# Nineteen filling products on TensorE before and among the first score maxima of an attention and gated-recurrence kernel

## The chip, the cores and the metric

The kernel runs on all 8 cores of one Trainium2 chip. Each core works on 2 of the 16 sequences (called 0 and 1 below), and no core waits for another. The metric is the device time of one execution in microseconds: the time of the slowest core, with what lies around its span. Over three runs the kernel took 120.65 us (median; 120.61 to 120.95).

The engines of a core are TensorE (PE in the profile: matrix products, its weight loads are PEld), VectorE (DVE), ScalarE (ACT), GpSimdE (POOL) and SyncE (SP, which here only issues DMAs). Each has its own instruction stream and takes it in the order written; streams meet at semaphores alone. TensorE's clock has two levels, 1.2 and 2.4 GHz; the profile writes the granted clock as 0.50 and 1.00.

## The reference, cut to what matters

Two residual blocks follow each other: an attention and a gated mixture of 16 exponential moving averages. In short (b is a sequence, h one of 16 heads of 16 channels, 256 rows of 256 channels):

```python
# block 0: attention; seq1 = x, seq2 = side input
query = seq2 + b_self
key   = concat([seq1 + b_prev, seq2 + b_self]); value = concat([seq1, seq2])
q, k, v = query @ Wq + bq, key @ Wk + bk, value @ Wv + bv          # 16 heads
score_prev = q . k[:l1] * SCALE, masked beyond seq_len1             # 256 x 256 a head
score_self = sum(q * k[l1:]) * SCALE                                # one a row
weights = softmax(concat([score_prev, score_self]))
x = x + (weights[:-1] @ v[:l1] + weights[-1:] * v[l1:]) @ Wo + bo
# block 1
ctx = ema(x, tau_ctx); gated = x * sigmoid([x, ctx] @ Wg + bg)
mod = 0.5 + sigmoid(gelu(x @ Wn1 + bn1) @ Wn2 + bn2)                # 16 modulators
temporal = sum_d softmax(blend)[d] * ema(gated * mod[d], tau[d])
out = (gelu(x @ Wsoma + bsoma) * sigmoid(temporal @ Wtemp + btemp)) @ Wout
x = x + layernorm(out) * gamma + beta
```

## The kernel before, in words

Weights and activations arrive by DMA. For the three projections each operand is split in two parts of fewer bits ("top" and "rest"): VectorE masks the low bits off (`cut`, L927), ScalarE copies the masked values (`cut_copy`, L718), VectorE or GpSimdE subtracts (`rest`, L932, L1312). A projection of one 128-wide block is then six products (`split_product`, L390), so a projection of 256 channels is twelve.

TensorE's stream begins with 14 products of a constant tile (`keep_warm`, L419: 128x128 weights, 512 columns, no reader), which wait for nothing but the constant. Then come, each behind its own waits, q of sequence 0 (`q_of(0)`, L632), k and the self keys of sequence 0 (`k_of(0)`, `ks_of(0)`), q and k of sequence 1 (`q_of(1)`, `k_of(1)`, L637 and L638), and the self scores of sequence 0 (`self_of(0)`, L640, eight small products).

On VectorE's stream the bias of q's first block (`bias_of`, L1168, from PSUM) stands ahead of the cut of the next input, so the projections of one input, the split of the next and the projections of that are one chain between VectorE and TensorE.

Each q and k is split in three bf16 parts that are stacked by DMA into `q_stack` and `k_stack`. The loop at L651 then runs over slots n = 0 to 45. In slot n TensorE computes scores of head n of the 32 (2 sequences x 16 heads) for the maximum alone (`max_scores`, L462, into one of two banks `m_bank`; the bank must have been read by the maximum of two slots before), then a quarter of another projection (`after_max`, L645). VectorE takes each row maximum (`maximum`, L983, called R0 to R31 below); among them stand other pieces of its stream: `middle_k(1)` behind R1, `self_products(1)` behind R5, `top_parts(0, 0)` behind R7. From slot 14 on the scores are computed again, less the maximum, and exponentiated (`scores`, L487; `weights`, L766). The order of all streams is written out by hand.

Which bank is free when is worked out in the table `uses` (L241 on): `s_bank[0]` holds q of sequence 1 until the semaphore `q_ready` counts it as read; `o_bank[1]` takes the self keys of sequence 0 later; `m_bank[1]` is first used by slot 1.

Of the kernel before, what the change touches and what calls it, by code (L numbers as in the profile page):

```python
# [68 lines left out]
def wait(eng, signal, b, n):  # L69

    eng.wait_ge(signal.sem, signal.per * b + n)


def build(nc, d, out):
    ctx = ExitStack()
    with ctx:
# [9 lines left out]
        def pair(name):  # L86
            return [sem(f"{name}{b}") for b in range(B)]
# [51 lines left out]
        def col(name, n=0):  # L139
# [7 lines left out]
                             for n in ("x", "x2"))  # L147
# [43 lines left out]
        m_bank, s_bank, o_bank, x_bank = ([ctx.enter_context(nc.psum_tensor(f"{n}_bank{i}", [P, 512], F32))  # L191
                                           for i in range(2)] for n in "msox")
# [27 lines left out]
        x2_cut, x_cut, x2_copied, x_copied, x2_rested, x_rested = (  # L220
            pair(n) for n in ("x2_cut", "x_cut", "x2_copied", "x_copied", "x2_rested", "x_rested"))
# [146 lines left out]
        def _(pe):  # L368
# [48 lines left out]
            def keep_warm(dst):  # L417

                mm(dst[:, :], warm[:, 0:P], warm[:, :], start=True, stop=True)  # L419
# [12 lines left out]
            def q_of(b):  # L432
                pe.wait_ge(x2_copied[b], 1)
                pe.wait_ge(x2_rested[b], 1)
                by_block("q", pe_q, b, wq_parts, x2_parts[b], True)

            def k_of(b):
                pe.wait_ge(x_copied[b], 1)
                pe.wait_ge(x_rested[b], 1)
                by_block("k", pe_k, b, wk_parts, x_parts[b], True)  # L440

            def ks_of(b, es=range(NB), ks=range(NB)):
                by_block("ks", pe_ks, b, wk_parts, x2_parts[b], False, es, ks)
# [7 lines left out]
            def self_of(b):  # L451

                wait(pe, self_prod_ready, b, 1)
                dst = bank("self", b)
                for t in range(NB):
                    for e in range(NB):
                        at = H * t + H // NB * e
                        last = mm(dst[:, at:at + H // NB], self_prod[:, e, blk(t)], head_of[:, :], start=True,
                                  stop=True)
                last.then_inc(pe_self.sem, 1)  # L460
# [166 lines left out]
            pe.wait_ge(set_dve, 1)  # L627
            for _ in range(WARM):
                keep_warm(o_bank[1])
            pe.wait_ge(wq_copied, 1)  # L630
            pe.wait_ge(wq_rested, 1)
            q_of(0)  # L632
# [1 line left out]
            pe.wait_ge(wk_rested, 1)  # L634
            k_of(0)
            ks_of(0)
            q_of(1)  # L637
            k_of(1)  # L638
            pe.wait_ge(loaded_ident, 48)
            self_of(0)  # L640

            def quarters(first, product_of, b):
                return {first + NB * n + k: (product_of, b, (n,), (k,)) for n in range(NB) for k in range(NB)}
# [7 lines left out]
            for n in range(B * H + LAG):  # L651
                if n >= LAG:
                    s = n - LAG
                    scores(s // H, s % H)
                if n < B * H:
                    max_scores(n // H, n % H)
                    if n == 4:
                        pe.wait_ge(wv_copied, 1)
                        pe.wait_ge(wv_rested, 1)
                    if n in after_max:  # L660
                        product_of, b, ns, ks = after_max[n]
                        product_of(b, ns, ks)
                    if n == 9:
                        top_rows(0, 0)
                    if n == 12:
                        self_of(1)
                if n >= LAG:
                    if s >= 5 and s % 4 in (1, 2):
                        values((s // 4 - 1) // 4, (s // 4 - 1) % 4, s % 4 - 1)
                    for stage in after_score.get(s, ()):  # L670
                        stage()
# [805 lines left out]
```

## Time and profile before

| | before |
|---|---|
| median of three runs (lowest to highest) | 120.65 us (120.61 to 120.95) |
| the profiled execution's own time | 120.31 us |
| its slowest core (core 2): span from first to last instruction | 118.5 us |
| spans of the eight cores | 117.0 to 118.5 us |
| busy: PE, DVE, ACT, POOL | 84%, 67%, 44%, 39% of the span |

Times in rows count from the start of a core's span, in microseconds. A row of a timeline gives the start, the time taken, engine, line, operation, what is written and read with the shape, how many such instructions were merged, and in square brackets the idle time of the engine before it with what ended it. Consecutive instructions overlap in a pipeline, so a start may lie before the end of the row above. The rows are those of core 2, the slowest, unless their group names another core.

### The profile page before, as it was taken

What the parts mean: (1) busy time and instruction counts of PE and PEld (TensorE: products, weight loads), DVE (VectorE), ACT (ScalarE), POOL (GpSimd) and SP (SyncE); (2) the same over time, 40 slices, a digit from 0 to 9 for tenths busy, and PEclk for the clock granted to TensorE, in tenths of its full rate; (3) what the DMA queues carried; (4) which work ended last, traced back from release to release, by engine and by line L of the source; (5) the groups of instructions that cost most, each with busy time, mean ns of one, the idle gap of its engine ahead of it and who ended that gap; (6) DMA issues with size and microseconds to landing.
All of it is one profiled execution on the core that took longest, in us unless ns stands there. A gap on an engine that the chain in (4) does not pass through costs nothing.

```text
span 118.5 us, 1938 instructions; the slowest of 8 cores (117.0 to 118.5 us)
## 1 busy us (share of the span) xinstructions
PE 99.9 (84%) x674; PEld 73.0 (62%) x674; DVE 79.8 (67%) x187; ACT 52.4 (44%) x106; POOL 46.3 (39%) x66
## 2 busy tenths in 40 slices
PE   5939968589799697999999995979999999899820
PEld 1318958378597463443667482857878978798500
DVE  2556696997978946976398950648984286719581
ACT  4946648730237646687665604574130411020200
POOL 6679564549000300000499300044557836632020
PEclk9995899855999999999999999999999999999999
DMA  2988489899606600000000000000000000000202
GB/s 56 181 272 218 96 251 235 125 276 228 166 9 171 183 10 3 0 4 0 10 0 0 0 0 6 0 0 0 0 3 0 0 8 0 0 0 0 89 0 89
DMA packets 6902, 7.96 MB, mean 67 GB/s; under 512 B 1525, under 2 KB 4871, under 8 KB 6893
## 3 DMA queue, kind: packets, MB, share of 16 engines
q1 hardware_dynamic: 6433, 7.35, 25.3%
q0 software_dynamic: 352, 0.45, 1.5%
q8 instruction: 5, 0.08, 0.3%
q10 hardware_dynamic: 108, 0.05, 0.2%
q14 instruction: 4, 0.03, 0.1%
HBM read 4.04 MB, written 0.52 MB: 39 GB/s over the span
## 4 chain that ended last, share of the span: by engine, by line
PE 46%; DVE 22%; issue 11%; DMA 6%; ACT 5%; POOL 5%; POOLq 1%; SPq 1%; DVEq 0%
PE o_bank L507 7%; PE x_bank L381 5%; PE m_bank L474 5%; PE s_bank L494 5%; DMA x2t<-in_x2t 5%; PE o_bank L381 4%; POOL qk_room L1372 4%; DVE row_max L983 4%; PE m_bank L552 3%; PE x_bank L390 3%; DVE x_rest L932 2%; DMA q_stack<-top_t 2%; DVE qf L1041 2%; PE o_bank L390 2%; PE m_bank L381 2%
## 5 line engine op out<-in xcount | busy, mean ns | idle before, releaser
L983 DVE TENSOR_REDUCE row_max<-m_bank 128x2 f32<-128x512 f32 x32 | 21.1, 688 | 5.2 <-PE m_bank L474 4.8
L773 ACT ACTIVATE probs<-s_bank 128x512 f32<-128x512 f32 x29 | 16.9, 598 | 10.5 <-PE s_bank L494 9.6
L474 PE MATMUL m_bank<-k_stack,q_stack 97*128 97x256 bf16 x64 | 13.6, 298 | 2.8 <-DVE row_max L983 1.9
L494 PE MATMUL s_bank<-q_stack,k_stack 100*128 100x256 bf16 x58 | 10.8, 276 | 1.3 <-ACT probs L773 1.0
L507 PE MATMUL o_bank<-probs,v_ones 128*32 128x256 f32 x128 | 10.0, 390 | 0.7 <-ACT probs L773 0.7
L1363 POOL TENSOR_TENSOR state_in<-far_in,mod_n 128x512 f32<-128x512 f32 (+1 forms) x4 | 4.6, 1165 | 12.5 <-DVE mod_n L1055 12.5
L1372 POOL TENSOR_TENSOR qk_room<-qk_room 128x448 f32<-128x448 f32 (+2 forms) x6 | 5.9, 976 | 7.1 <-DVE qk_room L1084 7.0
L474 PEld LDWEIGHTS m_bank<-k_stack,q_stack 97*128 97x128 bf16 x64 | 5.2, 106 | 5.1 <-DVE row_max L983 3.1
L494 PEld LDWEIGHTS s_bank<-q_stack,k_stack 100*128 100x128 bf16 x58 | 4.2, 99 | 6.3 <-ACT probs L773 2.9
L419 PE MATMUL o_bank<-warm 128*128 128x512 bf16 x20 | 6.7, 502 | 1.4 <-DVE warm L1149 1.4
L1381 POOL TENSOR_SCALAR soma_room<-blend,pow_col 128x256 f32<-128x256 f32 x2 | 0.9, 477 | 17.9 <-DVE blend L1212 17.9
L1372 POOL TENSOR_TENSOR qk_room<-qk_room,v_self 128x384 f32<-128x384 f32 (+3 forms) x8 | 5.9, 744 | 2.7 <-DVE v_self L1084 1.4
L1353 POOL TENSOR_TENSOR self_pv<-v_self,self_p 128x512 f32<-128x512 f32 x2 | 2.1, 1056 | 9.1 <-ACT self_p L764 9.1
L419 PEld LDWEIGHTS o_bank<-warm 128*128 128x128 bf16 x20 | 2.4, 123 | 5.0 <-issue 2.7
L507 PEld LDWEIGHTS o_bank<-probs,v_ones 128*32 128x32 f32 x128 | 2.6, 108 | 3.9 <-issue 2.1
L390 PE MATMUL x_bank<-wv_rest,x_top 128*128 128x256 f32 x12 | 5.0, 414 | 0.0
L1376 POOL TENSOR_TENSOR rstd<-var_eps,minus_half 128x2 f32<-128x2 f32 x2 | 1.4, 710 | 8.7 <-DVE var_eps L1126 8.7
L1041 DVE TENSOR_TENSOR_SCAN qf<-sp_u,x1t 128x256 f32<-128x256 f32 x4 | 3.9, 1025 | 0.0
L1066 DVE SCALAR_TENSOR_TENSOR kf<-qf,x1t 128x512 f32<-128x512 f32 x2 | 1.6, 824 | 3.4 <-ACT qf L820 3.4
L390 PE MATMUL x_bank<-wv_top,x_rest 128*128 128x256 f32 x12 | 3.8, 314 | 0.0
L390 PE MATMUL x_bank<-wv_top,x_top 128*128 128x256 f32 x12 | 3.7, 308 | 0.0
L718 ACT ACTIVATE x_top<-x_bits 128x516 fp32r<-128x516 f32 x4 | 2.5, 634 | 2.6 <-DVE x_bits L927 2.6
(281 smaller groups left out, 272.7 us busy)
## 6 DMA issues: line engine op xcount, KB each, us to landing
q_stack<-qk_room SPq DMA_DIRECT2D x12, 128.0 KB, 4.7
k_stack<-qk_room SPq DMA_DIRECT2D x9, 128.0 KB, 4.2
x2t<-in_x2t SPq DMA_DIRECT2D x2, 258.0 KB, 5.8
xt<-in_xt SPq DMA_DIRECT2D x2, 258.0 KB, 6.4
wg<-in_wg SPq DMA_DIRECT2D x1, 512.0 KB
out<-result SPq DMA_DIRECT2D x2, 256.0 KB, 2.1
k_stack<-qk_room POOLq DMA_DIRECT2D x3, 128.0 KB, 3.4
soma_room<-in_wq SPq DMA_DIRECT2D x1, 256.0 KB, 3.0
```

Source lines behind the costliest of these rows:

```text
L381: ins = mm(dst, lhs(k), rhs(k), start=(k == (kbs[0] if first is None else first)), stop=(k == (kbs[-1] if last_of is None else last_of)))
L390: last = mm(dst, x(k), y(k), start=(k == 0 and i == 0), stop=(k == NB - 1 and i == 2))
L419: mm(dst[:, :], warm[:, 0:P], warm[:, :], start=True, stop=True)
L474: last = mm(dst[:, T * t:T * t + T], q_stack[b][rows, slot(h), blk(t)], k_stack[b][rows, slot(h), :], start=True, stop=True)
L494: last = mm(dst[:, T * k:T * k + T], k_stack[b][rows, slot(h), blk(k)], q_stack[b][rows, slot(h), :], start=True, stop=True)
L507: last = mm(dst[32 * j:32 * j + 32, T * (g % 2):T * (g % 2) + T], v_ones[b][:, k, h, :], probs[:, h % 8, k, :], start=(k == 0), stop=(k == ...
L552: last = mm(dst[:, T * e:T * e + T], wg[:, k, blk(e)], x1t[b][:, k, :] if k < NB else ctx_t[:, k - NB, :], start=(k == 0), stop=(k == 2 * ...
L773: fn(probs[:, h % 8, :, :], halves(bank_of[f"a{h}", b]), ACT.Exp, scale=SCALE).then_inc(probs_ready.sem, 1)
L983: v.reduce_max(row_max[b][:, :, h], halves(bank_of[f"m{h}", b]), AX.X).then_inc(max_ready.sem, 1)
L1041: last = v.tensor_tensor_scan(ctx_t[:, c, :], sp_u[:, 0:1].to_broadcast([P, T]), x1t[b][:, c, :], 0.0, ALU.mult, ALU.add)
L1363: last = g.tensor_tensor(state_in[:, lo:hi, :], far_in[:, lo:hi, :], mod_n[:, k, :].unsqueeze(1).to_broadcast([P, hi - lo, D]), ALU.mult)
L1372: g.tensor_tensor(rows, rows, near_p[n % len(near_p)][:, :, 0:CH - n], ALU.add).then_inc(near_added.sem, 1)
```

## The change

Filling products (`keep_warm`: 512 columns, nobody reads the result) are added to TensorE's stream, 19 in all: three behind a new wait for the cut of sequence 0's side input (`x2_cut[0]`), ahead of the first projection; two between the self keys and q of sequence 1; two between q and k of sequence 1; six behind the self scores; and three each in slots 3 and 7 of the loop, behind the slot's quarter projection and behind a new wait that q of sequence 1 has been read (they write its bank). The first three write `o_bank[1]`, the ten that follow `m_bank[1]`. The other engines' streams are the same.

```diff
@@ -627,6 +627,9 @@
             pe.wait_ge(set_dve, 1)
             for _ in range(WARM):
                 keep_warm(o_bank[1])
+            pe.wait_ge(x2_cut[0], 1)
+            for _ in range(3):
+                keep_warm(o_bank[1])
             pe.wait_ge(wq_copied, 1)
             pe.wait_ge(wq_rested, 1)
             q_of(0)
@@ -634,10 +637,16 @@
             pe.wait_ge(wk_rested, 1)
             k_of(0)
             ks_of(0)
+            for _ in range(2):
+                keep_warm(m_bank[1])
             q_of(1)
+            for _ in range(2):
+                keep_warm(m_bank[1])
             k_of(1)
             pe.wait_ge(loaded_ident, 48)
             self_of(0)
+            for _ in range(6):
+                keep_warm(m_bank[1])
@@ -660,6 +669,10 @@
                     if n in after_max:
                         product_of, b, ns, ks = after_max[n]
                         product_of(b, ns, ks)
+                    if n in (3, 7):
+                        wait(pe, q_ready, 1, 1)
+                        for _ in range(3):
+                            keep_warm(s_bank[0])
                     if n == 9:
                         top_rows(0, 0)
```

## Rows read from the trace of the kernel before

**Rows 1.** Spans and mean granted clock of two cores

```profile
core 2: 118.5 us, clock 0.956
...
core 5: 117.3 us, clock 0.957
```

**Rows 2.** Granted clock in 40 equal slices of core 2's span, tenths

```profile
PEclk9995899855999999999999999999999999999999
```

**Rows 3.** Core 2 by stretches: from:to, length, busy and instructions by engine, clock, DMA

```profile
9.10:12.40 3.30, 3.08 (x15) 2.81 (x14) 2.28 (x6) 1.80 (x4) 2.98 (x3) 0.50 0.76 181
...
19.50:22.70 3.20, 2.21 (x19) 2.04 (x18) 2.30 (x8) 2.39 (x8) 0.72 (x2) 1.00 0.91 180
22.80:29.50 6.70, 5.46 (x26) 4.62 (x25) 5.96 (x11) 2.05 (x4) 4.95 (x6) 0.50 1.01 229
...
60.00:110.00 50.00, 47.03 (x296) 36.67 (x296) 32.72 (x69) 16.59 (x35) 22.90 (x28) 1.00 0.00 1
```

**Rows 4.** The same columns for a stretch of core 1

```profile
9.10:12.40 3.30, 2.18 (x19) 1.99 (x18) 2.58 (x7) 1.88 (x4) 2.97 (x3) 1.00 0.64 180
```

**Rows 5.** The same columns for a stretch of core 5

```profile
22.00:25.40 3.40, 3.15 (x16) 2.49 (x16) 3.37 (x6) 1.34 (x4) 2.63 (x2) 0.50 0.83 189
```

**Rows 6.** Timeline of core 2, DVE

```profile
7.12 0.54 DVE L927 TENSOR_SCALAR x_bits<-x2t 128x516 int32<-128x516 int32 x1 [1.63 <-DMA x2t<-in_x2t]
7.70 0.70 DVE L932 TENSOR_TENSOR x_rest<-x2t,x_bits 128x516 fp32r<-128x516 f32 x1
...
9.87 0.16 DVE L937 TENSOR_TENSOR bias_q<-x_bank,cols 128x1 f32<-128x1 f32 x1 [1.13 <-PE x_bank L390]
...
12.84 0.16 DVE L937 TENSOR_TENSOR bias_kp<-s_bank,cols 128x1 f32<-128x1 f32 x1 [0.49 <-PE s_bank L390]
...
23.45 1.29 DVE L983 TENSOR_REDUCE row_max<-m_bank 128x2 f32<-128x512 f32 x2
...
28.12 0.69 DVE L983 TENSOR_REDUCE row_max<-m_bank 128x2 f32<-128x512 f32 x1 [0.40 <-PE m_bank L474]
...
31.34 0.69 DVE L983 TENSOR_REDUCE row_max<-m_bank 128x2 f32<-128x512 f32 x1
```

**Rows 7.** Timeline of core 1, DVE

```profile
7.64 0.69 DVE L932 TENSOR_TENSOR x_rest<-x2t,x_bits 128x516 fp32r<-128x516 f32 x1
...
22.95 1.29 DVE L983 TENSOR_REDUCE row_max<-m_bank 128x2 f32<-128x512 f32 x2
```

**Rows 8.** Timeline of core 5, DVE

```profile
23.31 1.29 DVE L983 TENSOR_REDUCE row_max<-m_bank 128x2 f32<-128x512 f32 x2
...
30.30 0.68 DVE L983 TENSOR_REDUCE row_max<-m_bank 128x2 f32<-128x512 f32 x1
```

**Rows 9.** Core 5, DVE from 23.3 to 31.0 by line: count, busy, mean ns, idle before

```profile
L983 DVE TENSOR_REDUCE row_max<-m_bank 128x2 f32<-128x512 f32 x9 | 5.7, 682 | 0.0
```

**Rows 10.** Timeline of core 2, PE

```profile
1.45 5.25 PE L419 MATMUL o_bank<-warm 128*128 128x512 bf16 x14 [1.45 <-DVE warm L1149]
8.60 0.36 PE L390 MATMUL x_bank<-x_rest,wq_top 128*128 128x258 f32 x1 [1.90 <-DVE x_rest L932]
...
15.61 0.36 PE L390 MATMUL s_bank<-x_rest,wq_top 128*128 128x256 f32 x1 [0.68 <-ACT x_top L718]
...
19.82 1.03 PE L458 MATMUL x_bank<-head_of,self_prod 128*128 128x8 f32 x8 [0.26 <-issue]
21.58 0.38 PE L474 MATMUL m_bank<-k_stack,q_stack 97*128 97x256 bf16 x2 [0.73 <-DMA q_stack<-qk_room]
...
24.20 0.61 PE L474 MATMUL m_bank<-k_stack,q_stack 97*128 97x256 bf16 x2 [1.24 <-DVE row_max L983]
...
109.36 1.46 PE L419 MATMUL o_bank<-warm 128*128 128x512 bf16 x6
```

**Rows 11.** Timeline of core 5, PE: the scores of slot 8

```profile
29.21 0.39 PE L474 MATMUL m_bank<-k_stack,q_stack 97*128 97x256 bf16 x2 [0.63 <-DVE row_max L983]
```

**Rows 12.** Timeline of core 2, ACT: q of sequence 1 read whole

```profile
21.94 0.82 ACT L723 ACTIVATE qf<-s_bank,bias_q 128x256 f32<-128x256 f32 x2
```

## The prediction, made before the changed kernel ran

> **What bounds the kernel now.** I read the spans first. Core 2 ends last with 118.5 us; core 5 needs 117.3 us although its mean granted clock is the same, 0.957 against 0.956 [rows 1]. So a low clock as such does not make a core slow; where it falls does. The clock row of the page then shows it low in two places, around a tenth and around a fifth of the span, and full in every slice after that [rows 2]. The windows by stretch fix the places on core 2: level 0.50 (1.2 GHz) in 9.1 to 12.4, 1.00 (2.4 GHz) in 19.5 to 22.7, 0.50 again from 22.8 to 29.5, and 1.00 in 60 to 110, where TensorE is busy 47.03 of 50 us [rows 3]. Core 1 has 1.00 in the first of these places [rows 4], core 5 has its second low stretch at 22.0 to 25.4 [rows 5].
>
> What TensorE did before the clock fell stands in its timeline. Before the first fall: 14 filling products from 1.45 to 6.70, then 1.90 us of nothing until the rest of x2 is there at 8.60. Before the second: eight tiny products of 8 columns at 19.82, a wait for a DMA (0.73 us) up to 21.58, and behind two slots another wait of 1.24 us for VectorE's first maximum [rows 10]. Both falls stand behind thin work of TensorE. Which of several gaps brings the clock down, and on which core, these rows don't settle.
>
> Then I ask VectorE's timeline what a low clock costs, because after TensorE's slots the 32 maxima of VectorE set the pace. Between the rest of x2 (end 8.40) and the first maximum (start 23.45) core 2 waits for PE twice, 1.13 us ahead of bias_q and 0.49 us ahead of bias_kp; between the first maximum and the ninth (R8, end 31.34 + 0.69 = 32.03) a slot at the low clock keeps VectorE waiting, 0.40 us at 28.12 (one of two such rows) [rows 6]. On core 5 the nine maxima R0 to R8 stand in a stretch in which VectorE has no idle time ahead of any [rows 9]. From the end of R8 to the end of the span it is 118.5 - 32.0 = 86.5 us on core 2, and 117.3 - 31.0 = 86.3 us on core 5 [rows 1, 6, 8]. So what a core gains up to R8 it keeps to its end, and the whole question is how early R8 ends on the slowest core.
>
> **The change part by part.**
>
> *The price of one product.* Six of them took 1.46 us at 109.36 with the clock at 1.00 [rows 10]: 0.24 us each. At 0.50 I take twice that, 0.49 us.
>
> *First stretch, removed.* Core 1, whose clock stays at 1.00 there, needs 22.95 - (7.64 + 0.69) = 14.62 us from the rest of x2 to its first maximum [rows 4, 7]. Core 2 needs 23.45 - 8.40 = 15.05 us [rows 6]. If the first fall goes, core 2 gains 0.43 us. What is late next is VectorE itself, whose work between two inputs is the same on both cores.
>
> *Second stretch, removed.* From the start of R0 to the end of R8 core 2 takes 32.03 - 23.45 = 8.58 us [rows 6]; core 5 takes 30.30 + 0.68 - 23.31 = 7.67 us with VectorE never idle ahead of a maximum [rows 8, 9]. That is VectorE's own work, a floor that no TensorE clock goes below. Gain 0.91 us. Core 5's low stretch lies inside its eight slots too [rows 5], but early, where VectorE was still behind its own chain; so it cost nothing.
>
> *Three products ahead of the first projection.* They wait for the cut of x2, which ends at 7.12 + 0.54 = 7.66; q waits for the rest, which ends at 8.40, and TensorE starts 0.20 us later at 8.60 [rows 6, 10]. With the same 0.20 us the three run from 7.86 to 7.86 + 3 x 0.24 = 8.59. The cover is the subtraction on VectorE, and it is used up to 0.01 us. Queued behind the new wait is the whole of TensorE's stream, but all of it needs the rest anyway. Bounds: 0 to 0.1 us at full clock; 3 x 0.49 = 1.47, that is 0.73 us late, if the clock is low by then. I take 0.
>
> *Two and two products in the gaps.* 2 x 0.24 = 0.48 us in a gap of 0.68 us ahead of q of sequence 1, which ScalarE's copy ends [rows 10]; the gap ahead of its k is of the same kind. Hidden at full clock; at half clock 2 x 0.49 = 0.98 us, so up to 0.30 us late each. I take 0.
>
> *Six products behind the self scores.* The self scores end at 19.82 + 1.03 = 20.85; six products end at 22.3, the scores of slot 0 start at 21.58 now [rows 10]. They are pushed back by about 0.7 us, on a core whose DMA comes early. But VectorE takes them at 23.45 only [rows 6], so their cover is 23.45 - 21.58 - 0.38 = 1.49 us. Cost 0 at full clock. At half clock the six take 2.9 us, push slot 0 to 23.8 and R0 by about 0.7 us.
>
> *Slots 3 and 7.* 3 x 0.24 = 0.73 us of products behind the slot's quarter. In slot 8 of core 5, at full clock, TensorE sat idle for 0.63 us until a maximum gave the bank free [rows 11]; so 0.73 us is hidden but for 0.1 us, which the two banks ahead of VectorE absorb. Slot 3 is not seen at full clock on core 2; there VectorE has `middle_k(1)` in between, as it has `self_products(1)` ahead of slot 8, so I price it alike. Bounds: 0 to 0.1 us each at full clock, the whole 1.47 us each if the slots run at half clock and TensorE is what VectorE waits for. I take 0. The wait for q of sequence 1 to be read is over at 21.94 + 0.82 = 22.76 [rows 12], before slot 2 starts at 24.20 [rows 10]; slot 3 comes later still. Nothing waits there; behind it would stand all of TensorE.
>
> *The sum.* 118.5 - 0.43 - 0.91 = 117.2 us for core 2. Core 5 has the floor already and stays at 117.3 us or a little under it, so it takes the lead by 0.1 us at most. The profiled execution took 120.31 us, 1.8 us around its span; it becomes 119.0. The median of the runs shown is 120.65, 0.34 us above that execution; the same 1.34 us off it give **119.3 us**.
>
> *A rule weighed.* The rows price the two low stretches of core 2 at 1.34 us, 1.1% of its span. The Trainium skill, page "TensorE: Matmul & The Clock Gate", section "Part 1: The HAM clock gate", puts it lower: "the ramp penalty is <1% of a typical kernel span". By that rule an estimate for the whole gain is at most 1.2 us, and the time at least 119.5 us. My sum is by the rows.
>
> **The rivals.**
>
> *One fall stays.* Which core loses its clock differs within one execution (core 1 escapes the first fall, core 2 does not), and the time is that of the slowest of eight cores, so one core that still falls is enough. For it: the first three products fill only some 0.7 of the 1.90 us gap. Against: seven other places are filled too. If a first fall stays, 0.43 us are not gained, and the three products may run at half clock; if a second stays, 0.91 us. Time 119.7 to 120.2, say 119.8 us.
>
> *The products don't hold the clock.* They are hidden in gaps, and the clock falls as before, or R8 gets earlier and something else, such as the DMA that brings the maxima into the stacks, becomes late. Against the second: core 5 ends R8 at 30.98, only 0.3 us later than core 2 would (23.02 + 7.67 = 30.7), and its way from there to the end is no longer. Time 120.65 us.
>
> *Slower: the products run at half clock in front of VectorE.* If the clock is low when slot 3 comes, its three products take 1.47 us in a place where VectorE already waits for TensorE (0.40 us a slot, rows 6), so all of it lands on R4 and on all that follows. It decides from the clock level at slot 3. With the second low stretch as it is, 120.65 + 1.47 = 122.1 us; with the first fall gone besides, 121.7 us. For it: on core 2 the low stretch covers both slots now. Against: the six products just ahead are the longest filling of all, and the 14 at the start as well as the dense work of 60 to 110 go with a clock at 1.00.
>
> **How the numbers follow.** My sum 0.62 (its own range 118.9 to 119.7), one fall stays 0.17, no change 0.10, slower 0.11. A measurement of this kernel tells about 0.3% from no change, that is 0.36 us: below 120.29 is faster. Faster is the first two cases, 0.79; the same 0.10; slower 0.11. The range goes from 118.8, the sum with another 0.5 us off for a run whose inputs land early, to 120.3, the top of the second case; no change and slower are left out with 0.21.
>
> **What would show it.** Right: no core with 0.50 ahead of the last slices in the clock rows; VectorE without idle time for PE between R0 and R8, 7.7 us on every core; at most 14.7 us from the rest of x2 to R0; first projection still 0.2 us behind the rest; 86.4 us from R8 to the end. Wrong: a granted clock of 0.50 on some core between 8 and 30 us (second case if it is one core, third if all), products of slot 3 or 7 at 0.49 us spacing with VectorE waiting behind them (fourth), or a longer way from R8 to the end, which would be a new bound that I don't see.

## The result, and the profile after

The changed kernel took 119.13 us (median of six runs, 118.87 to 119.33), the kernel before 120.63 us in the same set (six runs, 120.25 to 121.33). The ratio is 0.9878 with a 95% interval of 0.9848 to 0.9908: 1.22% less time, 1.50 us between the medians. The prediction was 119.3 us with 118.8 to 120.3 around it. Ratios and their intervals here compare undisturbed executions alone: one in which the four cores of a die are slowed, or that takes over 1.5% more than the fastest of its kernel, is left out.

The profiled execution of the changed kernel took 119.22 us. Its slowest core is core 7 (the spans go from 116.5 to 117.4 us, before from 117.0 to 118.5). The rows show its clock row on the page, then the core by two stretches of [rows 3] (from:to, length, busy us and instructions of PE, PEld, DVE, ACT, POOL, granted clock, DMA share, GB/s):

```profile
PEclk9999999999999999999999999999999999999999
```

```profile
9.10:12.40 3.30, 2.15 (x19) 1.97 (x18) 2.48 (x6) 2.08 (x4) 3.17 (x3) 1.00 0.66 164
22.80:29.50 6.70, 6.39 (x48) 4.59 (x47) 6.67 (x13) 2.38 (x5) 4.96 (x6) 1.00 1.02 220
```

The slices that read 5 in [rows 2] are gone, and both stretches have the clock at 1.00 instead of 0.50. In the second TensorE now does 48 products where core 2 did 26, and VectorE is busy 6.67 of 6.70 us where it was busy 5.96.

VectorE's timeline on core 7, to be laid beside [rows 6], and its maxima between 23.1 and 30.9 by line (count, busy, mean ns, idle before), to be laid beside [rows 9]:

```profile
6.64 1.18 DVE L940 TENSOR_SCALAR x_bits<-x2t 128x516 int32<-128x516 int32 x1 [0.54 <-DMA x2t<-in_x2t]
7.85 0.69 DVE L945 TENSOR_TENSOR x_rest<-x2t,x_bits 128x516 fp32r<-128x516 f32 x1
...
9.74 0.16 DVE L950 TENSOR_TENSOR bias_q<-x_bank,cols 128x1 f32<-128x1 f32 x1 [0.81 <-PE x_bank L390]
9.82 0.80 DVE L940 TENSOR_SCALAR x_bits<-xt 128x516 int32<-128x516 int32 x1
...
23.19 1.29 DVE L996 TENSOR_REDUCE row_max<-m_bank 128x2 f32<-128x512 f32 x2
...
30.18 0.69 DVE L996 TENSOR_REDUCE row_max<-m_bank 128x2 f32<-128x512 f32 x1
```

```profile
L996 DVE TENSOR_REDUCE row_max<-m_bank 128x2 f32<-128x512 f32 x9 | 5.7, 687 | 0.0
```

The rest of x2 ends at 7.85 + 0.69 = 8.54, the first maximum starts 14.65 us later, and R8 ends at 30.18 + 0.69 = 30.87, that is 7.68 us after the start of R0. The nine maxima have no idle time ahead of any, which before was true of core 5 and not of core 2. From R8 to the end of the span it is 117.4 - 30.9 = 86.5 us, as before.

TensorE's timeline on core 7 around the filling products, to be laid beside [rows 10]:

```profile
7.87 0.82 PE L419 MATMUL o_bank<-warm 128*128 128x512 bf16 x3 [1.79 <-DVE x_bits L940]
8.74 0.36 PE L390 MATMUL x_bank<-x_rest,wq_top 128*128 128x258 f32 x1
...
14.51 0.60 PE L419 MATMUL m_bank<-warm 128*128 128x512 bf16 x2
15.35 0.36 PE L390 MATMUL s_bank<-x_rest,wq_top 128*128 128x256 f32 x1 [0.24 <-issue]
...
20.45 1.46 PE L419 MATMUL m_bank<-warm 128*128 128x512 bf16 x6
22.31 0.38 PE L474 MATMUL m_bank<-k_stack,q_stack 97*128 97x256 bf16 x2 [0.41 <-issue]
...
25.13 0.82 PE L419 MATMUL s_bank<-warm 128*128 128x512 bf16 x3
```

The second pair stands ahead of k and the last three in slot 7 in the same manner. None of these places makes the product behind it late for VectorE. So the account of the slowest core, before against after, is: the rest of x2 at 8.40 against 8.54, then 15.05 against 14.65, then 8.58 against 7.68, then 86.5 both times. The filling gained 0.40 + 0.90 = 1.30 us of the span, and 0.14 of it went to the later rest. The input itself did not land later: the cut of x2 starts at 6.64 us, where core 2 of before had 7.12, but it took 1.18 us instead of 0.54. It ends 0.30 us after a subtraction on GpSimdE that runs until 7.52 us; e6 shows more of this link.

The other cores repeat it. In all eight, 14.54 to 14.66 us pass from the rest to R0 and 7.67 to 7.69 us from the start of R0 to the end of R8; before it was 14.60 to 15.10 and 7.67 to 9.19. In the six runs of the changed kernel no core has a mean clock under 0.986, where the profiled execution of before had 0.955 to 0.985.

### The profile page after: what moved, and what is told of

It reads as the page before. It is cut to its first block, busy times and chain, and to the rows that moved or that the text cites. A ratio compares the mean times of both kernels' runs of the same rounds, so it can differ in the third digit from the quotient of the medians.

```text
span 117.4 us, 1976 instructions; the slowest of 8 cores (116.5 to 117.4 us)
## 1 busy us (share of the span) xinstructions
PE 100.0 (85%) x693; PEld 70.8 (60%) x693; DVE 80.5 (69%) x187; ACT 52.5 (45%) x106; POOL 46.3 (39%) x66
## 4 chain that ended last, share of the span: by engine, by line
PE 43%; DVE 25%; issue 10%; DMA 6%; ACT 5%; POOL 5%; POOLq 1%; SPq 1%; DVEq 0%
PE o_bank L507 7%; DVE row_max L996 6%; PE x_bank L381 5%; PE s_bank L494 5%; DMA x2t<-in_x2t 4%; PE o_bank L381 4%; POOL qk_room L1385 4%; PE m_bank L474 3%; PE m_bank L552 3%; PE x_bank L390 2%; DVE x_bits L940 2%; DMA q_stack<-top_t 2%; DVE qf L1054 2%; DVE x_rest L945 2%; PE m_bank L381 2%
## 5 line engine op out<-in xcount | busy, mean ns | idle before, releaser
L474 PE MATMUL m_bank<-k_stack,q_stack 97*128 97x256 bf16 x64 | 12.4, 275 | 1.5 <-DVE row_max L996 1.0
L390 PE MATMUL x_bank<-wv_rest,x_top 128*128 128x256 f32 x12 | 4.4, 364 | 0.0
L390 PE MATMUL s_bank<-x_rest,wk_top 128*128 128x258 f32 (+1 forms) x8 | 2.4, 302 | 1.3 <-DVE x_rest L945 1.2
```

The costliest lines, as they stand in the source:

```text
L390: last = mm(dst, x(k), y(k), start=(k == 0 and i == 0), stop=(k == NB - 1 and i == 2))
L474: last = mm(dst[:, T * t:T * t + T], q_stack[b][rows, slot(h), blk(t)], k_stack[b][rows, slot(h), :], start=True, stop=True)
```

## The experiments

The theory: the products pay by holding TensorE's clock at 2.4 GHz over two stretches, and nothing else in the change matters. The rivals: the new waits and the changed order of TensorE's stream do it; or only some of the products are needed; or the products cost something that a smaller or larger number would show. Each ratio is against the kernel before in the same set, with its 95% interval; the medians of before in the four sets of chip time are 120.63, 121.06, 120.96 and 121.12 us, so ratios are compared and not times.

| run | what | ratio to before | interval |
|---|---|---|---|
| the change | 3 + 10 + 6 products | 0.9878 | 0.9848 to 0.9908 |
| e1 | without the first three | 0.9892 | 0.9856 to 0.9929 |
| e2 | without the six | 1.0039 | 1.0012 to 1.0066 |
| e3 | without slots 3 and 7 | 0.9864 | 0.9830 to 0.9897 |
| e4 | all, of 8 columns each | 1.0003 | 0.9966 to 1.0039 |
| e5 | only slots 3 and 7 | 1.0102 | 1.0055 to 1.0148 |
| e6 | six ahead of the first projection | 0.9889 | 0.9833 to 0.9945 |
| e7 | six each in slots 3 and 7 | 0.9926 | 0.9893 to 0.9960 |
| e8 | change, blend behind R20 | 0.9834 | 0.9793 to 0.9875 |
| e9 | only the three and the six | 0.9918 | 0.9879 to 0.9957 |
| e10 | e8, nine loads later | 0.9836 | 0.9787 to 0.9885 |
| e11 | e10 without slots 3 and 7 | 0.9828 | 0.9774 to 0.9882 |
| c12 | the change once more | 0.9896 | 0.9850 to 0.9942 |

**e4, all nineteen products kept, with 8 columns instead of 512.** Every wait and the whole order stay; only the work goes.

```diff
-            def keep_warm(dst):
+            def keep_warm(dst, cols=512):
-                mm(dst[:, :], warm[:, 0:P], warm[:, :], start=True, stop=True)
+                mm(dst[:, 0:cols], warm[:, 0:P], warm[:, 0:cols], start=True, stop=True)
...
-                keep_warm(o_bank[1])
+                keep_warm(o_bank[1], 8)
```

> All 19 products stay where they are, with their waits, but each has 8 columns instead of 512, so that their instructions and their order are there and the work is not. Theory of the clock: both low stretches are back as before the change, 120.4 to 120.8 us. Rival (it is the order that helps: the added waits, the later start of slot 0, a spread of the slots): 119.1 us with whatever clock.

The time is that of the kernel before: 1.0003. On its slowest core (core 7) both low stretches are back, in the clock row of the page and in the windows of the core:

```profile
PEclk9995899855999999999999999999999999999999
```

```profile
9.20:12.50 3.30, 3.10 (x16) 2.84 (x15) 2.00 (x6) 1.99 (x4) 3.20 (x3) 0.50 0.75 213
22.90:29.60 6.70, 5.21 (x28) 4.45 (x28) 5.87 (x11) 2.22 (x5) 5.05 (x5) 0.50 0.94 208
```

The clock row is the one of [rows 2], digit for digit. Order and waits alone give nothing; this rival falls.

**e1, the first three products and their wait left out.**

```diff
-            pe.wait_ge(x2_cut[0], 1)
-            for _ in range(3):
-                keep_warm(o_bank[1])
             pe.wait_ge(wq_copied, 1)
```

> The change without the three products ahead of the first projection (and without their wait). Theory of the clock (each group of products keeps TensorE at 2.4 GHz over one hole of its work): on some of the eight cores the clock is at 0.50 again somewhere between 8 and 13 us, those cores start their first maximum about 0.4 us later after the rest of x2 (15.0 us against 14.6), the second stretch stays at full clock, and the time is 119.4 to 119.6 us. Rival (the six behind the self scores do all of it): 119.1 us as the change.

Cores 0 and 5 lose the clock in the first stretch, the other six keep it. On core 0, the slowest with a span of 118.0 us, the window and VectorE's timeline read:

```profile
9.10:12.40 3.30, 3.02 (x13) 2.76 (x14) 1.84 (x6) 2.02 (x4) 2.78 (x4) 0.50 0.78 220
```

```profile
8.07 0.69 DVE L942 TENSOR_TENSOR x_rest<-x2t,x_bits 128x516 fp32r<-128x516 f32 x1
...
23.87 1.29 DVE L993 TENSOR_REDUCE row_max<-m_bank 128x2 f32<-128x512 f32 x2
```

From the rest (end 8.76) to R0 it is 15.11 us, 0.46 more than on core 7 of the change, and R0 to R8 stays at 7.68. So the first three hold the first stretch and nothing else, and they are worth some 0.4 us on a core that would fall. In the median that is hard to see, as few cores fall (9 of 40 in its five compared executions have a mean clock under 0.986): the interval of e1 overlaps that of the change. It is the clock and the way to R0 of single cores that show it, and the count of such cores at the end of this section.

**e2, the six products behind the self scores left out.**

```diff
             self_of(0)
-            for _ in range(6):
-                keep_warm(m_bank[1])
```

> The change without the six products behind the self scores. Theory of the clock: the clock falls between 21 and 24 us on most cores as it did before the change, the products of slots 3 and 7 then run at about 0.43 us each on the cores where it is still low, R0 to R8 takes 8 to 9.5 us there instead of 7.7, and the time is 120.2 to 121.5 us. Rival (the pairs and the slots' products hold the clock without the six): no 0.50 between 20 and 30 us, 119.1 us.

This kernel is slower than the one before, 1.0039 with the whole interval above 1. All eight cores fall, between 21.9 and 23.9 us. Core 6, the slowest, in the window of the fall, then slot 3 on PE and R0, R4 and R8 on DVE; the last row is R4 on core 2 of the kernel before, which [rows 6] leave out:

```profile
23.20:29.90 6.70, 5.77 (x26) 4.26 (x26) 4.67 (x9) 1.70 (x3) 4.85 (x6) 0.50 1.01 230
```

```profile
26.84 1.06 PE L419 MATMUL s_bank<-warm 128*128 128x512 bf16 x2 [0.24 <-issue]
```

```profile
23.50 1.29 DVE L994 TENSOR_REDUCE row_max<-m_bank 128x2 f32<-128x512 f32 x2
...
28.36 0.69 DVE L994 TENSOR_REDUCE row_max<-m_bank 128x2 f32<-128x512 f32 x1 [1.59 <-PE m_bank L474]
...
32.67 0.69 DVE L994 TENSOR_REDUCE row_max<-m_bank 128x2 f32<-128x512 f32 x1
```

```profile
27.03 0.69 DVE L983 TENSOR_REDUCE row_max<-m_bank 128x2 f32<-128x512 f32 x1 [0.31 <-PE m_bank L474]
```

The products of slot 3 (one of the three has no record here) run at the low clock, VectorE waits 1.59 us ahead of R4 where it waited 0.31 before (the 0.40 of [rows 6] is R5's), and R0 to R8 takes 32.67 + 0.69 - 23.50 = 9.86 us instead of 8.58: both grow by 1.28 us. So the six are what holds the second stretch, and the pairs ahead of them don't hold it alone.

**e5, the slots' products alone on the kernel before.** This is the slower rival of the prediction, made real.

```diff
 (the kernel before)
+                    if n in (3, 7):
+                        wait(pe, q_ready, 1, 1)
+                        for _ in range(3):
+                            keep_warm(s_bank[0])
```

> The kernel before with nothing added but the products of slots 3 and 7 (and their wait). This makes the slower rival of the prediction: the clock is low when slot 3 comes. By that rival the three products of slot 3 take 1.3 to 1.5 us on the cores with a long second low stretch and land on R4 and all that follows: 121.5 to 122.1 us. Theory against it: the products make TensorE's work dense and the clock is back sooner, on all cores after one stretch, which pays for part of them: 120.5 to 121.2 us.

1.0102: a median of 122.03 us. On core 5, the slowest, the window, then slot 3 and the scores behind it on PE, then R4 on DVE:

```profile
24.00:30.00 6.00, 4.64 (x19) 3.35 (x20) 4.37 (x8) 2.02 (x4) 4.43 (x4) 0.50 0.99 245
```

```profile
27.50 1.50 PE L419 MATMUL s_bank<-warm 128*128 128x512 bf16 x3
28.80 0.63 PE L474 MATMUL m_bank<-k_stack,q_stack 97*128 97x256 bf16 x2
```

```profile
29.47 0.69 DVE L987 TENSOR_REDUCE row_max<-m_bank 128x2 f32<-128x512 f32 x1 [1.59 <-PE m_bank L474]
```

The three products push the scores behind them by 28.80 - 27.50 = 1.30 us, 0.43 each. The wait of R4 is 1.59 us, where it was 0.31 on core 2 of before, and R0 to R8 takes 9.86 us, where it took 8.58: 1.28 us more in both. The same three products that cost nothing in the change cost over a microsecond when the clock is low: their price is set by what stands ahead of them.

**e3, the change without the slots' products.**

```diff
-                    if n in (3, 7):
-                        wait(pe, q_ready, 1, 1)
-                        for _ in range(3):
-                            keep_warm(s_bank[0])
```

> The change without the products of slots 3 and 7 (and without their wait). Theory of the clock with the six in the main part: the falls of the kernel before all came ahead of slot 3, so with the six in place no core falls, 119.1 us. Rival (the products in the slots are what keeps it from falling in the slots, where TensorE waits for VectorE's other pieces): some core shows 0.50 between 22 and 32 us and is late at R8 by 0.2 to 0.9 us, 119.4 to 120.0 us.

0.9864, the same as the change within the intervals. Core 6, the slowest, keeps its clock through all the slots, and its nine maxima have no idle time (window; then DVE by line):

```profile
22.80:32.00 9.20, 6.40 (x51) 5.05 (x51) 9.06 (x21) 2.86 (x7) 5.39 (x6) 1.00 1.01 222
```

```profile
L992 DVE TENSOR_REDUCE row_max<-m_bank 128x2 f32<-128x512 f32 x9 | 5.7, 682 | 0.0
```

With the six in place the slots' own work is enough here, and no gain from the products in slots 3 and 7 can be told. Five of e3's six executions stand behind the ratio; the sixth took 122.84 us with three cores at a mean clock of 0.949 to 0.955, and no trace shows where they fell.

**e7, six products each in slots 3 and 7,** to measure how much cover the slots have.

```diff
                         wait(pe, q_ready, 1, 1)
-                        for _ in range(3):
+                        for _ in range(6):
                             keep_warm(s_bank[0])
```

> The change with six instead of three products in each of slots 3 and 7. By the prediction TensorE's idle time in a slot at full clock is about 0.63 us and VectorE is the bound, so three products just fit; three more at 0.22 us push the next scores back by 0.5 to 0.65 us a slot, less what the second bank absorbs: R8 0.6 to 1.2 us later, 119.7 to 120.3 us. Rival (TensorE has more room in the slots than that): 119.1 us.

0.9926. Core 5, PE and then DVE; the first maximum there starts at 23.34:

```profile
25.28 1.47 PE L419 MATMUL s_bank<-warm 128*128 128x512 bf16 x6
26.59 0.38 PE L474 MATMUL m_bank<-k_stack,q_stack 97*128 97x256 bf16 x2
```

```profile
27.01 1.29 DVE L996 TENSOR_REDUCE row_max<-m_bank 128x2 f32<-128x512 f32 x2 [0.40 <-PE m_bank L474]
...
29.00 1.27 DVE L996 TENSOR_REDUCE row_max<-m_bank 128x2 f32<-128x512 f32 x2
```

Six products push the scores behind them by 26.59 - 25.28 = 1.31 us, 0.22 us each. In slot 3 VectorE then waits 0.40 us, and R0 to R8 grows from 7.67 to about 8.17 us on every core; behind slot 7 it does not wait. So slot 3 hides three products and not six, slot 7 hides both; the expectation had put R8 0.6 to 1.2 us later, since it counted on both slots.

**e6, six products ahead of the first projection instead of three.**

```diff
             pe.wait_ge(x2_cut[0], 1)
-            for _ in range(3):
+            for _ in range(6):
                 keep_warm(o_bank[1])
```

> The change with six instead of three products ahead of the first projection. By the prediction the cover of the three (the subtraction behind the cut) is used up, so three more at 0.22 us delay the first projection and, as everything hangs on that chain, the end: 0.65 us, 119.8 us. Rival (the chain has slack behind the first projection, such as the landing of x): 119.1 to 119.3 us.

The executions divide. Three of seven, those behind the ratio of 0.9889, took 119.26 to 119.77 us, and by their time e6 can't be told from the change: for them the expected 119.8 us missed and the rival held. The other four took 121.22 to 122.58 us, each with one or two cores at a mean clock of 0.947 to 0.978. The profiled execution is one of these four (121.22 us), and its cores show both cases. First core 0, which keeps its clock; PE, DVE and POOL, then the same piece of POOL on core 7 of the change:

```profile
8.80 0.47 PE L390 MATMUL x_bank<-x_rest,wq_top 128*128 128x258 f32 x1
```

```profile
7.66 0.69 DVE L945 TENSOR_TENSOR x_rest<-x2t,x_bits 128x516 fp32r<-128x516 f32 x1
...
9.92 0.16 DVE L950 TENSOR_TENSOR bias_q<-x_bank,cols 128x1 f32<-128x1 f32 x1 [1.18 <-PE x_bank L390]
9.99 0.43 DVE L940 TENSOR_SCALAR x_bits<-xt 128x516 int32<-128x516 int32 x1
...
22.96 1.29 DVE L996 TENSOR_REDUCE row_max<-m_bank 128x2 f32<-128x512 f32 x2
```

```profile
8.83 1.30 POOL L1325 TENSOR_TENSOR wk_rest<-mixed,o_t 128x512 fp32r<-128x512 f32 x1 [0.33 <-DVE o_t L940]
```

```profile
9.03 1.31 POOL L1325 TENSOR_TENSOR wk_rest<-mixed,o_t 128x512 fp32r<-128x512 f32 x1 [0.33 <-DVE o_t L940]
```

The projection does start late, 8.80 - 8.35 = 0.45 us behind the rest instead of 0.20, and `bias_q` waits 1.18 instead of 0.81 us. But the cut of x behind it took 0.43 us instead of 0.80, and R0 starts 22.96 - 8.35 = 14.61 us after the rest, as in the change. The delay was given back one instruction later, and the rows of GpSimdE show where it went: the cut ends 0.29 us after GpSimdE's subtraction here (10.42 against 10.13) and 0.28 us after it in the change (10.62 against 10.34), although it started later here. So it had that subtraction to wait for in any case, and its longer row in the change holds this wait.

Then core 7 of the same execution, the slowest with a span of 119.4 us where the others have 116.6 to 117.5 (window; PE; R0 on DVE):

```profile
8.60:10.40 1.80, 1.80 (x5) 0.59 (x4) 0.90 (x2) 1.09 (x2) 1.47 (x3) 0.50 0.90 298
```

```profile
8.45 2.74 PE L419 MATMUL o_bank<-warm 128*128 128x512 bf16 x6 [2.09 <-DVE x_bits L940]
10.63 0.78 PE L390 MATMUL x_bank<-x_rest,wq_top 128*128 128x258 f32 x1
```

```profile
25.35 1.29 DVE L996 TENSOR_REDUCE row_max<-m_bank 128x2 f32<-128x512 f32 x2
```

Here the clock was down behind an idle time of 2.09 us, the six took 2.74 us instead of 1.46, and the first projection starts 1.51 us behind the rest (which ends at 9.12). R0 comes 16.23 us after it, 1.6 us later than on the cores that keep their clock. So more products in this place are no free reserve: where the clock is lost before they start, they delay all that follows. For the other three long executions no trace shows the place.

**e9, the three and the six alone (nine products).**

```diff
             ks_of(0)
-            for _ in range(2):
-                keep_warm(m_bank[1])
             q_of(1)
-            for _ in range(2):
-                keep_warm(m_bank[1])
             k_of(1)
...
-                    if n in (3, 7):
-                        wait(pe, q_ready, 1, 1)
-                        for _ in range(3):
-                            keep_warm(s_bank[0])
```

> The change with nine products only: the three ahead of the first projection and the six behind the self scores; no pairs, none in slots 3 and 7. Theory of the clock: these two groups fill the holes behind which the clock fell in the kernel before, so no core shows 0.50 between 8 and 32 us, R0 to R8 takes 7.67 us, and the time is that of the change, 119.0 to 119.5 us. Rival (the pairs are needed to carry the clock from one dense part to the next): some core shows 0.50 between 14 and 22 us, with the six then at 0.43 us each and slot 0 pushed back, 119.6 to 121 us.

In the profiled execution no core loses its clock; core 3, the slowest, from 8 to 32:

```profile
8.00:32.00 24.00, 17.81 (x129) 14.51 (x129) 20.52 (x53) 12.87 (x28) 14.06 (x19) 1.00 0.87 210
```

Core 3 is the slowest for another reason, a wait of 0.67 us for the landing of x. The ratio, 0.9918, lies above that of the change, and the mean clocks suggest why: in 6 of the 10 executions that are compared one core has a mean clock of 0.972 to 0.985, under the 0.986 that no core of the change's first set goes below. These six took 119.77 to 120.96 us, the other four 119.23 to 119.72. Of the 80 cores counted that way 6 fell below 0.986; of the 376 of the change, c12, e3, e6, e7, e8, e10 and e11, which all keep the two pairs, 6 did. So the pairs may hold the clock on a core now and then. In which stretch such a core falls these executions don't record, and the interval of e9 overlaps that of c12, so this is not shown.

**e8, the change with `blend_softmax` moved on VectorE from ahead of R0 to behind R20.** With the clock held, VectorE's stream sets the time up to R0; this takes a piece of it away there.

```diff
             middle_q(1)
-            blend_softmax()
             for n in range(B * H):
                 maximum(n // H, n % H)
+                if n == 20:
+                    blend_softmax()
```

> The change, and on VectorE's stream the softmax of the blend weights (five small steps, 2.2 us in all) moved from ahead of the first maximum to behind R20, where nothing is lost that comes before slot 35. Theory (with the clock held VectorE's own stream is the bound up to R8): R0 starts as soon as the scores of slot 0 are there, 0.6 to 1.2 us earlier, and the time is 118.0 to 118.6 us. Rival (TensorE or the stacks' DMAs are the next bound right away, or the steps at R20 cost what they save): 119.0 to 119.3 us.

0.9834. From the rest to R0 it is now 13.56 to 14.42 us, and R0 now waits for TensorE's slot 0 on every core, 1.06 to 1.92 us, as core 1 shows (R0 on DVE):

```profile
22.98 1.29 DVE L996 TENSOR_REDUCE row_max<-m_bank 128x2 f32<-128x512 f32 x2 [1.58 <-PE m_bank L474]
```

**e10, e8 with the later loads of SyncE's queue behind the first maxima,** in case they hold up the DMAs of the stacks that slot 0 needs.

```diff
-            for name, dst in loads_rest[:5]:
-                load(dst, name, loaded_rest)
             stack_parts(sp_eng, 1, q_part, q_stack, (q_high, q_mid, q_low), q_stacked, 0)
...
             sp_eng.wait_ge(max_stacked[0][0], 16)
+            for name, dst in loads_rest[:5]:
+                load(dst, name, loaded_rest)
+            sp_eng.wait_ge(max_stacked[1][0], 16)
             for name, dst in loads_rest[5:]:
```

> The change with the softmax of the blend weights behind R20 (as in the run with that move alone) and, on SyncE's queue, the weight loads that stood among the stacks moved behind the first maxima's DMA, and the last four loads behind the next one. Theory (with the blend out of the way R0 waits for the scores of slot 0, and on the slow cores these wait for the stacks' DMAs, which share their time with the loads): slot 0 starts when the six products end, R0 starts 13.6 to 13.7 us after the rest of x2 on every core instead of 13.6 to 14.4, and the time is 118.2 to 118.6 us. Rival (the stacks' DMAs wait for something else, or the loads moved collide with the maxima's DMAs later): no gain over the move of the blend alone, or a longer way from R8 to the end than 86.5 us.

0.9836, no different from e8. Six cores come down to 13.57 to 13.93 us, but two stay late, with 14.08 and 14.21 us. TensorE's timeline of one of them, core 4:

```profile
20.97 1.46 PE L420 MATMUL m_bank<-warm 128*128 128x512 bf16 x6
22.62 0.38 PE L475 MATMUL m_bank<-k_stack,q_stack 97*128 97x256 bf16 x2 [0.19 <-issue]
```

Counted from its own rest (8.95 us) the six start 12.02 us later, as on the other cores (11.85 to 12.21). What is late is slot 0: 22.62 - 20.97 = 1.65 us behind the start of the six on core 4 and 1.93 on core 2, the other late one, against 1.29 to 1.44 on the rest, with a wait whose end the profile doesn't name. The loads were not the whole cause.

**e11, e10 without the products of slots 3 and 7** (the edits of e10 and e3 together).

```diff
 (the kernel of e10)
-                    if n in (3, 7):
-                        wait(pe, q_ready, 1, 1)
-                        for _ in range(3):
-                            keep_warm(s_bank[0])
```

> The run with the blend and the loads moved, without the products of slots 3 and 7. Theory: the slots' products were never needed, the six hold the clock: the same time as with them, 118.2 to 118.6 us, R0 to R8 7.67 us. Rival (with R0 earlier the slots run closer to VectorE and the products are needed, or in the way): a core with 0.50 between 22 and 32 us and up to 0.9 us more, or up to 0.2 us less.

The lowest ratio of all, 0.9828, with a median of 118.88 us over the five executions behind it; its spans in the profiled execution are 115.9 to 116.4 us, those of the change in the same set 116.8 to 118.0. The intervals of the two overlap, so the gain over the change (118.88 to 119.69, 0.7%) is carried by the spans more than by the ratio. What is late in it (core 1, DVE; then core 6, PE):

```profile
22.21 1.29 DVE L993 TENSOR_REDUCE row_max<-m_bank 128x2 f32<-128x512 f32 x2 [1.06 <-PE m_bank L475]
```

```profile
20.43 1.46 PE L420 MATMUL m_bank<-warm 128*128 128x512 bf16 x6
21.90 0.38 PE L475 MATMUL m_bank<-k_stack,q_stack 97*128 97x256 bf16 x2
```

Slot 0 starts when the six end, without a wait, while VectorE stands idle for it. Whether the six are what holds it is not shown: slot 0 starts 13.16 to 13.55 us after the rest here, and 12.92 to 13.93 us in the kernel before, which has no such products and waits for the stack's DMA instead. Fewer of them weren't tried.

**c12, the change once more,** beside e9, e10 and e11.

> The change once more, beside the three others on their chip. Every theory: 119.1 us, less 1.2% against the kernel before; no 0.50 between 8 and 32 us except on a core whose x2 lands late (cut after 8.3 us), where the three products can come too late for it.

0.9896, in agreement with 0.9878. No core falls, but core 5 shows another cause of lateness (PE; then DVE):

```profile
23.42 0.38 PE L474 MATMUL m_bank<-k_stack,q_stack 97*128 97x256 bf16 x2 [1.47 <-DMA q_stack<-qk_room]
```

```profile
23.90 1.29 DVE L996 TENSOR_REDUCE row_max<-m_bank 128x2 f32<-128x512 f32 x2 [0.71 <-PE m_bank L474]
```

The DMA of the stack lands late there and costs R0 0.71 us; the span is 118.0 us. In this execution the lateness comes from such a landing, not from the clock.

**The falls, counted over all profiled executions.** There is one for each of the fourteen kernels, with eight cores. Without 512-column products ahead of the first projection (before, e1, e4, e5) 12 of 32 cores fall to 0.50 in the first stretch, between 8 and 13 us; with three (nine kernels) 1 of 72 does, core 3 of e2; with six (e6) 1 of 8. Without the six behind the self scores (before, e2, e4, e5) 29 of 32 cores fall between 21 and 31 us; with them (ten kernels) none of 80. This is the firmest evidence for the two groups, firmer than the ratio of e1.

## Why the prediction held, and where a step missed

**Which core and which floor.** The prediction compared two cores of the same mean clock, 118.5 and 117.3 us [rows 1], and took from each stretch the time of the core that did not suffer: 14.62 us to R0 from core 1 [rows 7], 7.67 us to R8 from core 5 [rows 8, 9]. Measured on core 7: 14.65 and 7.68 us, and 7.67 to 7.69 on all eight cores. That the floor is one number on every core is the strongest sign that the step was right. One reading beside it missed: the sum left core 5 at 117.3 us because it "has the floor already", but it has that of the second stretch alone. It loses its clock in the first stretch too and takes 15.03 us from the rest to R0; after the change its span is 117.0 us. Its second low stretch is also half as long as core 2's (3.4 against 6.7 us), so place is not all that differs; but cores 1 and 7 of before, low for about 3.4 us as well and from about 23.4 us on, took 8.32 and 8.36 us from R0 to R8 where core 5 took 7.67, so the place does count.

**First stretch, 0.43 us.** Measured 15.05 to 14.65, 0.40 us; e1 brings 0.46 us back on a core that falls. The three products are no guarantee: on core 3 of e2 they ran from 8.69 to 9.51, and the clock fell at 9.66 all the same.

**Second stretch, 0.91 us.** Measured 8.58 to 7.68, 0.90 us; e2 and e4 bring it back.

**From R8 to the end, unchanged.** 86.5 us, as taken.

**From the span to the time.** This step was mis-sized. The sum gave a span of 117.2, measured 117.4, since the rest of x2 is ready 0.14 us later on the core that is now the slowest; the profiled execution was to take 119.0 and took 119.22. Then the prediction added 0.34 us, by which the median of before stood above its profiled execution. In the changed kernel the median (119.13) stands 0.09 us below it. The two misses, 0.22 too little and 0.43 too much, cancel in part and leave 119.3 against 119.13, so that the number comes this close is in part luck. An offset between a single execution and a median is a property of that execution, not of the kernel, and is not to be carried over.

**Price of a product.** 0.24 us was the duration of six merged products divided by six; but consecutive products overlap. By rows of six and of three it is (1.46 - 0.82) / 3 = 0.21 us, and six products in e7 pushed the scores by 1.31 us, 0.22 each. At half clock 0.43 instead of 0.49 (e5: 1.30 for three).

**Three products ahead of the first projection.** The step missed in its size. It let them start 0.20 us after the cut, as the projection does after the rest, and so used up the cover but for 0.01 us. They started 0.05 us after it: at 7.87, with the cut over at 6.64 + 1.18 = 7.82. At 0.22 each q could follow at 8.53, and it starts at 8.74, 0.20 behind the rest, as without them. So some 0.2 us of cover was left. A second cover that the prediction didn't see stands behind it: in e6 0.25 us of delay vanished in the cut of x, which had GpSimdE's subtraction to wait for. The prediction's other bound, late if the clock is low by then, is what core 7 of e6 shows: with six products 1.31 us on top of the usual 0.20.

**The six.** The prediction let them push slot 0 to 22.3 and hid that in VectorE's work up to R0. On core 7 slot 0 does start at 22.31, but not for the reason given: the six are over by about 21.9 (20.45 + 1.46) and the row has another 0.41 us of waiting. Over the cores slot 0 starts at 21.19 to 22.31, before at 21.07 to 22.22: the six mostly fill the time in which slot 0 waits for its DMA anyway (0.73 us in [rows 10]). They were hidden, as said, and e11 shows that VectorE's own work was the cover: with `blend_softmax` away VectorE waits 1.06 us for the slot behind the six.

**Slots 3 and 7.** Taken at 0 to 0.1 us each, measured 0 (no idle time ahead of any of the nine maxima). The rows of slot 8 [rows 11] served well for slot 3: e7 shows cover for three there and not for six. What the prediction didn't ask is whether they are needed; in e3 the clock holds without them. It counted nineteen products as one remedy, but the three (e1) and the six (e2) do the work that could be shown.

**The slower rival.** It was priced at 122.1 us with the decision at the clock level in slot 3. e5 costs 1.0% (0.55 to 1.48%) where 1.47 of 120.65 us, 1.2%, was put, since a product there takes 0.43 and not 0.49 us; the place, the wait of R4, is as described. In e2 the same mechanism is at work, with the first stretch held. It lost here because the six stand ahead of the slots. One argument against it rests on a row that says otherwise: the 14 products at the start took 5.25 us on core 2 [rows 10], 0.38 us each. That is nearer to the 0.43 of the low level than to the 0.21 of the full one, although the profile writes the clock there as 1.00.

**One fall stays.** No core of the profiled executions of the change or of c12 shows it. It is not gone for good: in two of the six executions of c12 one core has a mean clock of 0.983, and these two took 120.17 and 120.23 us where the other four took 119.27 to 119.78. These are at the top of the 119.7 to 120.2 us that this rival was given; what was missing is that it comes and goes with the execution. (The rival counts seven other places that are filled; there are five.)

**The weighed rule.** The two stretches were worth 1.22% of the time, with an interval of 0.92 to 1.52%. The Trainium skill, page "TensorE: Matmul & The Clock Gate", section "Part 1: The HAM clock gate", puts the ramp at under 1% of a typical kernel span, from which at least 119.5 us was estimated. That sentence is about the slow products with which a kernel begins; the prediction carried it over to two falls in the middle of one. Measured is 119.13 us; the interval reaches below 1%, its middle lies above, and the measurement decides. The rows of this kernel, 0.43 + 0.91 us, were the better guide.

## What to carry to other kernels

Compare the cores of one execution before pricing a low clock: two cores with the same clock share differed by 1.2 us of span here, because only those stretches cost where TensorE holds up the next engine; and the core that did not suffer gives the floor to count with. Put filling ahead of the stretch, in a gap that another engine's work covers, and find by leaving groups out which are needed (the three and the six here; the two pairs stay open); the same products inside a stretch that is already slow make the kernel slower than none. Once the clock is held, ask again who is last: here VectorE's own order, and moving one piece of it took the ratio from 0.988 to 0.983, with intervals that still overlap.

## What the runs showed of the hardware that was not expected

- On core 7 of the change TensorE took up the filling products 0.05 us after VectorE's cut released them (7.82 to 7.87), and the first projection 0.20 us after the subtraction that releases it (8.54 to 8.74). One latency for both was wrong.
- VectorE's cut of a 128x516 tile waits for a subtraction that GpSimdE has begun. Over the profiled executions 190 cuts of the first x2 and x start while such a subtraction (L1312 before) runs: they took 0.42 to 1.55 us, and all but six end 0.27 to 0.31 us after it; those six, which start within its last 0.1 us, end up to 0.42 us after it. The 34 others took 0.42 to 0.54 us.
- Which core loses its clock is not fixed by the program alone: without the first three products two of eight cores fell in the first stretch in the profiled execution, without the six all eight fell in the second.
